# Projection parts taken from PSUM, and the causal mask of the full attention's maxima added by VectorE

### Which function is being tuned?

```python
x = x + attn_a(layernorm(x))   # 16 heads of 16, causal, scores/4 - dist*slope[h], softmax, @ Wo.T
x = x + ffn(layernorm(x))      # r * (relu(k)^2 @ W_v), r and k from token-shifted inputs
x = x + attn_b(layernorm(x))   # q = (h @ Wq + bq)/4, k, v; window of 64 keys on either side
x = x + ffn(layernorm(x))
```

### Which lines change?

Projection (`project`, used by `proj_a` and `proj_b`): the copy `full` of PSUM goes. ScalarE makes the high part straight from PSUM, VectorE makes the rest as PSUM minus high for every item, ScalarE the middle part, GpSimd the low part of every item. The query's factor 0.25 is applied in both reads (`proj_a`), or GpSimd multiplies Wq and its bias by it once at the start of stage two (`proj_b`). A PSUM bank is freed by the rest instead of by the copy. ScalarE's order is now high(i+1), mid(i). Full attention: the 160 mask matmuls go; VectorE adds a wide float32 mask, loaded after the projection, while it takes the maximum, with a memset ahead. The cores' constants change with it.

```diff
@@ project: vector
             for it in of_chunk[c]:
-                dve.wait_ge(qk_ready, it.n + 1)
...
-                dve.tensor_scalar(full[:, it.n % 4, 0:size(ch)], pQK[:, it.n % 4, 0:size(ch)],
-                                  qk_bias[:, it.which, it.half:it.half + 1], 0.25 if it.which == 0 else 1.0,
-                                  ALU.add, ALU.mult).then_inc(full_done, 1)
+                dve.wait_ge(high_done, it.n + 1)
+                wait_past(dve, low_done, it.n - 3)
+                scalar, op = (qk_bias[:, it.which, it.half:it.half + 1], ALU.add) if loaded else (
+                    0.25 if it.which == 0 else 1.0, ALU.mult)
+                dve.scalar_tensor_tensor(out=rest[:, it.n % 4, 0:size(ch)], in0=pQK[:, it.n % 4, 0:size(ch)],
+                                         scalar=scalar, in1=parts[it.n % slots][:, 0, 0:size(ch)], op0=op,
+                                         op1=ALU.subtract).then_inc(rest_done, 1)
@@ project: pool (take_high, and VectorE's own items, go)
+        def low(it):
             cols = size(chunks[it.chunk])
             gp.wait_ge(mid_done, it.n + 1)
             gp.tensor_tensor(parts[it.n % slots][:, 2, 0:cols], rest[:, it.n % 4, 0:cols],
-                             parts[it.n % slots][:, 1, 0:cols], ALU.subtract).then_inc(pool_low_done, 1)
+                             parts[it.n % slots][:, 1, 0:cols], ALU.subtract).then_inc(low_done, 1)
@@ project: scalar
-            act.activation(parts[it.n % slots][:, 0, 0:cols], full[:, it.n % 4, 0:cols], ACT.Copy
-                           ).then_inc(high_done, 1)
+            out, source = parts[it.n % slots][:, 0, 0:cols], pQK[:, it.n % 4, 0:cols]
+            if loaded:
+                op = act.activation(out, source, ACT.Identity, bias=qk_bias[:, it.which, it.half:it.half + 1])
+            else:
+                op = act.activation(out, source, ACT.Copy, scale=0.25 if it.which == 0 else 1.0)
+            op.then_inc(high_done, 1)
...
             high(its[0])
-            high(its[1])
-            mid(its[0])
-            for it in its[2:]:
-                high(it)
+            for i in range(1, len(its)):
+                high(its[i])
+                mid(its[i - 1])
             if c + 1 < len(chunks):
                 copy_T(c + 1)
-            for it in its[1:]:
-                mid(it)
+            mid(its[-1])
@@ project: tensor
-                wait_past(pe, full_done, it.n - 3)
+                wait_past(pe, rest_done, it.n - 3)
@@ project_and_attend_full: sync
             projection.wait_done(sp)
+            sp.dma_start(mask_wide[:], consts["mask_wide"]).then_inc(wide_loaded, 16)
@@ project_and_attend_full: tensor
-                mm = pe.matmul(bank[0:QW, 0:p.width], queries(s, h, p.tile * QW, QW, rows), keys(h, p.key, p.width, rows),
-                               start=True, stop=not p.diagonal)
-                if p.diagonal:
-                    mm = pe.matmul(bank[0:QW, p.width - QW:p.width], identb[0:QW, 0:QW], mask_q[0:QW, 0:QW],
-                                   start=False, stop=True)
-                mm.then_inc(ring_ready, 1)
+                pe.matmul(bank[0:QW, 0:p.width], queries(s, h, p.tile * QW, QW, rows), keys(h, p.key, p.width, rows),
+                          start=True, stop=True).then_inc(ring_ready, 1)
@@ project_and_attend_full: vector
             def piece(bank, place, p):
+                out = maxes[:, p.turn, p.head * SEG_TILES + p.tile, p.part:p.part + 1]
+                if not p.diagonal:
+                    dve.wait_ge(ring_ready, place + 1)
+                    dve.reduce_max(out, bank[0:QW, 0:p.width], AX.X).then_inc(ring_read, 1)
+                    return
...
+                turn = len(diagonals) % 4
                 dve.wait_ge(ring_ready, place + 1)
-                dve.reduce_max(maxes[:, p.turn, p.head * SEG_TILES + p.tile, p.part:p.part + 1], bank[0:QW, 0:p.width],
-                               AX.X).then_inc(ring_read, 1)
+                dve.memset(held[:, turn:turn + 1], 0.0)
+                dve.tensor_tensor_reduce(masked[:, turn, 0:p.width], bank[0:QW, 0:p.width],
+                                         mask_wide[:, BANK - p.width:BANK], 1.0, LOWEST, ALU.add, ALU.max,
+                                         accum_out=out).then_inc(ring_read, 1)
@@ mix_attend_band_and_mix: gpsimd (tensor, scalar and vector wait for it ahead of the projection)
+            pool.tensor_scalar(wq_sb[:], wq_sb[:], 0.25, None, ALU.mult)
+            pool.tensor_scalar(qk_bias[:, 0], qk_bias[:, 0], 0.25, None, ALU.mult).then_inc(quartered, 1)
```

More of the change, by code:

```diff
@@ L125, in project @@
     n_rows = max(ch.start + size(ch) for ch in chunks)
-    Item = namedtuple("Item", "n chunk which half on_vector")
+    Item = namedtuple("Item", "n chunk which half")
     items = []
@@ L130, in project @@
         kinds = [(w, m) for m in range(CH) for w in which]
-        for i, (which, m) in enumerate(kinds):
-            items.append(Item(len(items), c, which, m, i == 3))
+        for which, m in kinds:
+            items.append(Item(len(items), c, which, m))
     of_chunk = [[it for it in items if it.chunk == c] for c in range(len(chunks))]
[L135 to L139, removed]
     seen, pairs = set(), []
@@ L168, in project @@
         w_sb = [sb(f"w{n}_sb", [P, CH, C]) for n in "qkv"]
-        qk_bias = sb("qk_bias", [P, 2, CH])
         v_bias = sb("v_bias", [P, C])
@@ L181, in project @@
     columns = max(size(ch) for ch in chunks)
-    full = sb("full", [P, 4, columns])
     rest = sb("rest", [P, 4, columns])
@@ L204, in project @@
     qk_ready = sem("qk_ready")
-    full_done = sem("full_done")
     high_done = sem("high_done")
-    pool_rest_done = sem("pool_rest_done")
-    dve_rest_done = sem("dve_rest_done")
+    rest_done = sem("rest_done")
     mid_done = sem("mid_done")
-    pool_low_done = sem("pool_low_done")
-    dve_low_done = sem("dve_low_done")
+    low_done = sem("low_done")
     v_ready = sem("v_ready")
@@ L265, in sync @@
             for i, it in enumerate(of_chunk[c], -len(of_chunk[c])):
[L267 to L270, removed]
+                sp.wait_ge(low_done, it.n + 1)
                 if goes_direct(it):
@@ L312, in take_mid @@
             gp.tensor_tensor(parts[it.n % slots][:, 2, 0:cols], rest[:, it.n % 4, 0:cols],
-                             parts[it.n % slots][:, 1, 0:cols], ALU.subtract).then_inc(pool_low_done, 1)
+                             parts[it.n % slots][:, 1, 0:cols], ALU.subtract).then_inc(low_done, 1)
         for c in range(len(chunks)):
[L316 to L320, removed]
+            for it in of_chunk[c][:-1]:
+                low(it)
             if c + 2 < len(chunks):
                 norm(gp, c + 2)
-            take_mid(mine[-1])
+            low(of_chunk[c][-1])
     def statistics(dve, c):
@@ L353, in vector_first @@
         if c == 0 and not loaded:
-            dve.memset(qk_bias[:], 0.0)
             dve.memset(v_bias[:], 0.0).then_inc(bias_set, 1)
@@ L388, in vector @@
                 normal(dve, c + 2)
[L389 to L392, removed]
     def scalar(act):
@@ L403, in high @@
             cols = size(chunks[it.chunk])
-            act.wait_ge(full_done, it.n + 1)
+            act.wait_ge(qk_ready, it.n + 1)
             wait_past(act, parts_stored[it.n % slots], stored(it.n % slots, it.n))
-            act.activation(parts[it.n % slots][:, 0, 0:cols], full[:, it.n % 4, 0:cols], ACT.Copy
-                           ).then_inc(high_done, 1)
+            out, source = parts[it.n % slots][:, 0, 0:cols], pQK[:, it.n % 4, 0:cols]
[4 more added lines that the diff above has]
+            op.then_inc(high_done, 1)
         def mid(it):
             cols = size(chunks[it.chunk])
[L412 to L415, removed]
+            act.wait_ge(rest_done, it.n + 1)
             act.activation(parts[it.n % slots][:, 1, 0:cols], rest[:, it.n % 4, 0:cols], ACT.Copy
@@ L466, in wait_psum_read @@
         pe.wait_ge(xnT_done, 2 * len(chunks))
-        pe.wait_ge(full_done, len(items))
+        pe.wait_ge(rest_done, len(items))
         pe.wait_ge(v_done, len(pairs))
@@ L595, in normalise, with project_and_attend_full @@
         ).then_inc(ring_read, 1)
-def project_and_attend_full(nc, stage, consts, ident, identb, q_extra, k_extra, project_into, load_later, q_parts,
-                            k_parts, v_sb, o_rows):
+def project_and_attend_full(nc, stage, consts, ident, identb, q_extra, k_extra, project_into, load_later, mask_wide,
+                            masked, q_parts, k_parts, v_sb, o_rows):
     with ExitStack() as ctx:
@@ L621, in project_and_attend_full @@
         probs = sb("probs", [P, 2, HG, widest])
-        mask_q = sb("mask_q", [P, P], BF16)
         mask_k = sb("mask_k", [P, P], BF16)
+        held = sb("held", [P, 4])
         maxes = sb("maxes", [QW, len(TURNS), ROWS, MAX_PARTS])
@@ L650, in project_and_attend_full @@
         c_loaded = sem("c_loaded")
+        wide_loaded = sem("wide_loaded")
```

(37 more changed lines are left out.)

### Where does the old version spend its time?

One profiled execution on the slowest core, in us unless ns is written; L12 is line 12 of the kernel. 1 busy time (PEld: TensorE's weight loads), 2 busy tenths in 40 slices (PEclk: granted clock), 3 DMA queues, 4 the chain that ended last, 5 costly groups with the idle time before them and its releaser, 6 DMA issues. The chain is left out here.

```text
span 675.1 us, 11942 instructions; the slowest of 8 cores (667.9 to 675.1 us)
## 1 busy us (share of the span) xinstructions
PE 579.0 (86%) x4506; PEld 357.7 (53%) x4506; DVE 434.9 (64%) x1302; ACT 300.4 (44%) x542; POOL 177.8 (26%) x265
## 2 busy tenths in 40 slices
PE   3649967999999999999999999779892459998697
PEld 2437723455555555555565555466651236666475
DVE  4536587889867878878656662264551569883652
ACT  1313502544555666666677667233332024445341
POOL 2536610111100231221222457333454000000132
PEclk9778866888888999999999999889997559999889
DMA  5388996995035000000000000000057754000001
GB/s 151 82 174 137 72 93 128 188 193 132 1 96 160 1 2 1 3 1 1 2 2 2 2 4 2 1 0 1 18 102 107 159 132 132 2 4 3 2 16 63
DMA packets 38115, 40.04 MB, mean 59 GB/s; under 512 B 12938, under 2 KB 31866, under 8 KB 37930
## 3 DMA queue, kind: packets, MB, share of 16 engines
q1 hardware_dynamic: 36906, 39.10, 31.2%
q0 software_dynamic: 1152, 0.17, 0.2%
HBM read 26.70 MB, written 9.12 MB: 53 GB/s over the span
## 5 line engine op out<-in xcount | busy, mean ns | idle before, releaser
L986 DVE TENSOR_REDUCE full_maxes<-full_pM 116x1 f32<-116x444 f32 (+12 forms) x421 | 223.2, 568 | 67.4 <-PE full_pM L865 33.7
L976 ACT ACTIVATE full_probs<-full_pS 116x696 f32<-116x696 f32 (+4 forms) x320 | 186.1, 629 | 135.1 <-PE full_pS L904 113.4
L862 PE MATMUL full_pM<-full_k_local,full_q_local 117*116 117x401 bf16 (+10 forms) x352 | 122.6, 362 | 1.5 <-DVE full_maxes L986 1.2
L920 PE MATMUL full_pO<-full_probs,v_far 116*32 116x348 f32 (+4 forms) x1280 | 112.0, 423 | 0.1
L904 PE MATMUL full_pS<-full_q_local,full_k_local 120*116 120x348 bf16 (+4 forms) x512 | 106.0, 286 | 2.5 <-ACT full_probs L976 1.8
L862 PEld LDWEIGHTS full_pM<-full_k_local,full_q_local 117*116 117x116 bf16 x352 | 45.5, 134 | 66.1 <-DVE full_maxes L986 57.3
L904 PEld LDWEIGHTS full_pS<-full_q_local,full_k_local 120*116 120x116 bf16 (+1 forms) x512 | 60.2, 133 | 21.8 <-ACT full_probs L976 10.6
L1366 DVE CUSTOM_DVE_ANT_0 band_masked<-band_pM,mask_q 128x256 bf16<-128x256 f32 (+1 forms) x138 | 48.7, 404 | 13.2 <-issue 12.3
L1355 ACT ACTIVATE band_probs<-band_pS 128x1024 f32<-128x1024 f32 (+2 forms) x40 | 37.6, 942 | 42.1 <-PE band_pS L1292 41.7
L1251 PE MATMUL band_pM<-band_k_op,band_q_op 96*128 96x256 bf16 (+1 forms) x138 | 28.1, 300 | 18.8 <-DMA band_k_op<-k_parts 18.1
L920 PEld LDWEIGHTS full_pO<-full_probs,v_far 116*32 116x32 f32 (+1 forms) x1280 | 25.6, 109 | 33.0 <-issue 24.7
(11 more groups left out here) (208 smaller groups left out, 878.2 us busy)
## 6 DMA issues: line engine op xcount, KB each, us to landing
band_q_op<-q_parts SPq DMA_DIRECT2D x18, 145.0 KB, 3.2
band_k_op<-k_parts SPq DMA_DIRECT2D x18, 145.0 KB, 3.3
full_k_local<-k_parts SPq DMA_DIRECT2D x12, 200.5 KB
full_k_local<-k_parts SPq DMA_DIRECT2D x6, 401.0 KB
full_q_local<-q_parts SPq DMA_DIRECT2D x24, 72.5 KB
full_q_local<-q_parts SPq DMA_DIRECT2D x12, 145.0 KB
q_parts<-proj_b_parts SPq DMA_DIRECT2D x4, 348.0 KB, 7.3
k_parts<-proj_b_parts SPq DMA_DIRECT2D x4, 348.0 KB, 9.6
```

The source lines that it names most:

```text
L862: mm = pe.matmul(bank[0:QW, 0:p.width], queries(s, h, p.tile * QW, QW, rows), keys(h, p.key, p.width, rows), start=True, stop=not p.diagonal)
L920: mm = pe.matmul(pO[VW * h:VW * (h + 1), unit.lo:unit.width], v_sb[0:rows, unit.tile, g * HG + h], probs[0:rows, u % 2, h, unit.lo:unit.wi ...
L976: act.activation(probs[0:rows, u % 2, 2 * pair:2 * pair + 2, unit.lo:unit.width], pS[0:rows, pair, :, unit.lo:unit.width], ACT.Exp).then_i ...
L986: dve.reduce_max(maxes[:, p.turn, p.head * SEG_TILES + p.tile, p.part:p.part + 1], bank[0:QW, 0:p.width], AX.X).then_inc(ring_read, 1)
```

### How fast was the old version?

| | us |
|---|---|
| time, median of 2 runs | 677.18 (674.42 to 679.93) |
| time of the profiled execution | 676.93 |
| span of its slowest core (core 1) | 675.1 |
| busy, PE / DVE / ACT / POOL | 579.0 / 434.9 / 300.4 / 177.8 |

### Faster or slower?

Run time went down by 1.5%.

| | before | after |
|---|---|---|
| time, median | 680.98 us (10 runs) | 669.01 us (11 runs) |
| ratio, 95% interval | | 0.9852 (0.9795 to 0.9910) |
| profiled execution: time | 676.93 us | 669.01 us |
| its span, slowest core | 675.1 us (core 1) | 667.2 us (core 6) |

The before's median is of ten runs here, the two known earlier among them. The change is about 10 us faster. The interval does not reach 1, but it does not settle whether the gain is more or less than 2%.

The account below looks back on a forecast made before the run. TensorE was taken to bound the full attention from 150 to 400 us, VectorE second. 677 - 8 (mask matmuls) + 6 (new TensorE waits) - 4 (projections) = 671 us, with 659 to 684 in 8 of 10 cases.

Parts of the forecast that it names:

- The full attention is paced by TensorE, and 160 mask matmuls give back about 8 us: Full attention, 150 to 400 us: TensorE busy nearly throughout, so removing 160 mask matmuls saves about 8 us.
- The slot of 0.05 us per mask matmul: Full attention, TensorE: the next matmul starts 0.05 us after a mask matmul, though its record lasts 0.22 us.
- VectorE pays 38 us and causes about 6 us of new waits: Full attention: VectorE rises from 189 to about 227 of 250 us; with three banks, TensorE waits about 6 us more.
- The sum of 0.24 us per piece: Masked maximum on VectorE: memset 59 ns, accumulator read 80 ns, some 0.1 us issue; 38 us over 160 pieces.
- the way to the other side: 150 to 300 us: VectorE sets the pace, half its 38 us lands on the end, less 12 us gains: about 684.
- the mask half: Full attention: mask matmuls removed and the mask added on VectorE, together claimed to net about -2 us.
- The chain loses a link, worth about 4 us, mostly in the second projection: Projections: each item's chain loses GpSimd's rest of 0.81 us; mostly at its ends and in the second projection, about -4 us.

Follow-up runs that it names:

- the projection half: The change with its mask part undone: projection parts made from PSUM, the 160 mask matmuls and plain maxima as in the kernel before; ratio 0.9855 (0.9767 to 0.9944).

### Why the time came out so

**The outcome's main cause.** About 10 us came off (ratio 0.9852), from two places. TensorE no longer runs the 160 mask matmuls of the full attention, which gives 6.8 us there, less about 3 us for the load of the mask that VectorE now adds. And the second projection's parts are ready sooner: from its first matmul to the first band piece 39.2 us instead of 45.3. Forecast was 671 us with a range of 659 to 684, measured 669.01. The sum is right to 2 us, but three of its terms were not: 4 to 5 us too much was put down for VectorE, the load of 3 us was left out, and the projections got 2 us too little. These errors partly cancel, so that the nearness of the sum is in part luck.

**"The full attention is paced by TensorE, and 160 mask matmuls give back about 8 us": held.** With only the mask moved to VectorE, the local part of the full attention (first to last scores on local keys) took 221.3 us on every core, against 227.5 in the kernel before at full clock, and 227.4 with the mask matmuls put back into the change. Another 0.7 us or so came off ahead of it (46.9 to 46.2 us from the first local piece to the first local scores). Together 6.8 us net. In the trace of the kernel before the next matmul starts a median of 55 ns behind a mask matmul (all 160, core 6), 8.8 us in all. The slot of 0.05 us per mask matmul was read from two neighbouring starts, not from the record's 0.22 us, and that was the step that kept the term from being four times too large. The Trainium skill gives an isolated gap of N/2.4 + 2.5 ns at full clock (TensorE: Matmul & The Clock Gate, section "Back-to-back issue gap"). By it 116 columns are an estimated 51 ns; the trace's 50 ns of that pair agree, and so, within 4 ns, does the median of 55.

**"VectorE pays 38 us and causes about 6 us of new waits": the step that failed.** VectorE paid next to nothing. From the first to the last piece on local keys its busy time, with overlaps counted once, was 197.55 us before and 198.12 after. The sum of 0.24 us per piece added three rows that do not add: the memset (59 ns) is recorded inside the masked operation, the accumulator read (82 ns) overlaps the next one, and the 0.1 us of "issue" was a wait for TensorE's piece under another name. That last was seen when a copy of 100 columns was put ahead of the memset, so that the copy carried the wait: 27.0 us of issue went away, and 17.5 us of waiting for PE stood before the copy. From 8 or 9 us of slots to 6.8 net leaves 1 to 2 us for VectorE, where 6 were forecast. The same experiment gives the price of real work there: the copies raised VectorE's busy time by 25.0 us and the stretches by 5.9 us (3.4 in the local part, 2.5 ahead of it), while its idle time ahead of the pieces fell from 46.2 to 27.5. So 6 us of waits go with 25 us of real work, where the forecast had put them beside 38, and the way to the other side, VectorE as pace-setter and 684 us, rested on the same wrong sum.

**A term that was missing: the mask's load, and TensorE's clock behind it.** The wide mask is 238 KB, loaded ahead of the local keys just when the DMA queues are busy (a share of about 0.9 to 1.1 in nearly every 5 us from 115 to 135 us). With only this load added to the projection half, and nothing reading it, the way from the first piece to the first local piece grew from 52.6 to 55.4 us (means over the cores). One part is the wait of the second turn's scores for the small transfer of maxima, 1.2 to 1.9 us without the load, 2.5 to 3.8 on the cores at full clock with it. The Trainium skill says that transfers issued by the scalar, sync or gpsimd engine run on the same 16 DMA engines and interleave (DMA: Bandwidth & Descriptors, section "Issuing engines are not separate DMA queues"). The trace agrees: with the load in SyncE's queue, the last of these transfers, issued from GpSimd's, took 11.3 to 12.6 us from issue to landing, without it 10.0 to 10.7. The other part is the clock. Within 2 us of the end of that wait, on either side, the granted clock fell to 1.2 GHz, and came back 3.4 or 6.8 us later. In the three kernels without the load (24 cores, waits of at most 2.1 us) that never happened between 118 and 150 us; in the seven with it, on 39 of 56 cores, each after a wait of 2.2 to 4.4 us, while five cores with waits of 2.4 to 3.5 us kept their clock. By the length of these stretches at half clock it cost an estimated 1.7 to 3.4 us on a core that was at full clock before. So by stretches the mask half is worth about 4 us net (6.8 less about 3), where the forecast had 2.

**"The chain loses a link, worth about 4 us, mostly in the second projection": right in place, short in size, and only part of the reason.** The link was also misnamed. What goes is VectorE's copy (0.70 us at 464 columns), and GpSimd's rest, 1.07 us at that width, becomes a read of VectorE of 0.70: about 1.0 us off an item in all, with the high part 0.05 longer. The first projection did end earlier (first maxima piece at 83.6 us without the copy against 85.4 with it, means over 48 and 32 cores), but the first local piece gained little: 139.9 us without the copy and 140.0 with it in the kernels with the mask's load, 137.0 and 137.8 in those without. In the second projection, the stretch to the first band piece went from 45.3 to 39.2 us (medians over the cores). With the copy kept and only ScalarE's order changed it took 39.8; with the copy gone and the old order 42.8. What happens there is seen in ScalarE's timeline of the old kernel, core 1 (start, duration, line, what, idle before):

```profile
496.43 1.29 ACT L407 ACTIVATE proj_b_parts<-proj_b_full 128x464 bf16<-128x464 f32 x2 [0.95 <-DMA q_parts<-proj_b_parts]
...
497.62 0.99 ACT L399 ACTIVATE proj_b_xnT<-proj_b_pT 128x464 f32<-128x464 f32 x2
...
498.50 1.55 ACT L416 ACTIVATE proj_b_parts<-proj_b_rest 128x464 bf16<-128x464 f32 x3
```

and of the changed one, core 1:

```profile
479.60 0.59 ACT L381 ACTIVATE proj_b_parts<-proj_b_rest 128x464 bf16<-128x464 f32 x1 [0.45 <-DVE proj_b_rest L343]
...
480.09 0.63 ACT L373 ACTIVATE proj_b_parts<-proj_b_pQK,qk_bias 128x464 bf16<-128x464 f32 x1
...
480.62 0.58 ACT L381 ACTIVATE proj_b_parts<-proj_b_rest 128x464 bf16<-128x464 f32 x1
...
484.04 0.65 ACT L373 ACTIVATE proj_b_parts<-proj_b_pQK,qk_bias 128x464 bf16<-128x464 f32 x1 [2.84 <-DMA k_parts<-proj_b_parts]
```

In the old order the middle part of the chunk's second item stands behind the high parts of the third and fourth, which wait for earlier stores to free their slots, and behind two transpose copies; then three middle parts come in one lump, at 498.50, and their stores with them. In the new one that middle part is done at 481.2, before the wait for the store. The stores of that chunk left at 497.19, 500.26, 501.68 and 502.08 before, and at 481.35, 482.38, 486.34 and 487.71 after. The last landed 8.6 us after its issue in the first, 5.2 us in the second, and the band's loads wait for it:

```profile
502.08 8.61 DMA k_parts<-proj_b_parts
510.77 0.57 SPq L1188
```

```profile
487.71 5.21 DMA k_parts<-proj_b_parts
493.00 0.57 SPq L1165
```

The forecast named the chain, GpSimd's rest of 0.81 us, and did not price the reordering that the diff also made. By stretch the order is worth about 3 us (means of 44.2 to 40.9 with the copy, and 43.0 to 39.9 without) and the copy's removal about 1. By time it is the other way round. On cores of one clock (mean 0.86 to 0.905), the kernel before with the new order alone gained 0.7 us (671.2 to 670.5, and a ratio of 0.9998, 0.9936 to 1.0061). In another call the kernel with the new order and the mask on VectorE, but the copy kept, gained 5.7 (671.0 to 665.3), and with the copy removed too 9.0 (662.0): 3.3 us for the copy's removal, of which the stretch shows about 1. By difference about 5 us are left for the mask half, close to the 4 of its stretches. So the copy's removal was worth some 3 us of time in that call, though the intervals of the two ratios (0.9919 and 0.9860) overlap. That the new order is worth any is not shown: it moved the stretch in each pair, and its gain in time is not clear of noise. Where the rest of its stretch goes stays open; with one profiled execution of each kernel, part of it may be chance.

### What carries over to other kernels?

Price a matmul that goes by the distance of neighbouring starts, and an operation of several records by the union of its time with its neighbours', not by their sum: a memset, an accumulator read and an "issue" gap that were summed to 38 us came to 0.6 us of work. Where an operation without a wait of its own shows issue ahead of it, look for the helper instruction that carries the wait. Count the load of a new constant as a cost, and look where it lands: in full DMA queues it delays small transfers that others wait for. Where TensorE waits longer for them, look at its granted clock behind the wait, as a lower clock there can cost as much again. When a diff also changes the order of one engine's queue, ask which cheap, ready step stands behind one that waits for a store.

### What did the runs show of the hardware that was not expected?

- The masked maximum (float32 from PSUM plus a float32 mask in SBUF, bf16 out, with accumulator) takes as long as a plain maximum: 548 and 546 ns for 380 columns, 454 and 457 for 290. Its memset (59 ns) and accumulator read (82 ns) overlap their neighbours, so that 160 of them added 0.6 us to VectorE's busy time.
- A load of 238 KB that nothing read cost TensorE part of its clock: behind a wait of 2.5 to 3.8 us, up from 1.2 to 1.9, it ran at 1.2 GHz for 3.4 or 6.8 us.
- The cores that were not granted full speed between about 110 and 220 us, six of eight in the profiled execution of before and two of eight after, had 0.81 of it there, a value of its own and no mix of full and half: in the kernel before it stood for 109 us without a break.
- ScalarE's copy of 464 columns takes 548 ns from PSUM to float32 and 586 from SBUF to bf16, but 643 from PSUM to bf16 with a bias per partition; without the bias, 444 columns from PSUM to bf16 took 541. At 232 columns the two reads from PSUM to bf16 took 447 ns with the bias and 362 without. So the bias, or the function that takes it (Identity instead of Copy; the two were not told apart), and not PSUM, costs about 0.1 us in the second projection. By the Trainium skill's table (VectorE: DVE Perf Modes, section on the TRN2 errata) 464 columns are an estimated 530 ns from PSUM and 573 from SBUF; the first two reads agree within 3.5%, the one with bias is longer.
